# Two streams of expert tiles: the largest expert alone in one, the others by rising size in the other, with other row sizes and load order

## The diff under test

Stream A has 16 tiles and only the largest expert (or, where that has fewer, what is beyond the table's end); stream B has 23 and all others, from the smallest up. The order is four A tiles, B and A in turn up to tile 27, then eleven B tiles. Only the largest expert is guessed. The first B tile's weights are loaded once the routing is known, all four pieces ahead of the loop over tiles.

```diff
-NA = 20
+NA = 16
         def tile_of(k):
-            return nth(k) if stream(k) == 0 else NTI - 1 - nth(k)
+            return nth(k) if stream(k) == 0 else NA + nth(k)
@@ start of each feed-forward, GpSimd
-                if g == 1:
-                    early(1, 1, 0)
-                    early(1, 1, 1)
-                    early(1, 2, 0)
                 pool.wait_ge(S["rte"], g + 1)
                 bias(0)
                 pool.wait_ge(S["pfA"], 64 * (g + 1))
                 for piece in range(2):
                     weights(0, 1, piece)
                     weights(0, 2, piece)
...
                 for k in range(NX):
                     tokens(k)
...
-                    early(1, 1, 0)
-                else:
-                    early(1, 2, 1)
+                for layer in (1, 2):
+                    for piece in range(2):
+                        weights(LEAD, layer, piece)
                 for k in range(NTI + 1):
                     n = NTI * g + k
                     if k < NTI:
                         nx = after(k)
-                        if k == LEAD - 1:
-                            pool.wait_ge(S["pfB"], 64 * (g + 1))
-                            for piece in range(2):
-                                weights(LEAD, 1, piece)
-                                weights(LEAD, 2, piece)
                         pool.wait_ge(S["hmm"], 4 * n + 2)
                         if nx < NTI:
                             weights(nx, 1, 0)
...
-                    if g == 0 and k < 3:
-                        early(1, (1, 2, 2)[k], (1, 0, 1)[k])
                     if g == 0 and LAST_A < k <= LAST_A + 4:
...
-                        pool.dma_start(out=cols(dst), in_=rows(src)).then_inc(S[done], 16)
+                        pool.dma_start(out=dst, in_=src).then_inc(S[done], 16)
@@ opening, GpSimd
-            pool.wait_ge(S["lx3"], 16)
-            pool.dma_start(out=cols(wv_a), in_=rows(wvT)).then_inc(S["lwv"], 16)
-            pool.dma_start(out=cols(wo_a), in_=rows(woT)).then_inc(S["lwo"], 16)
+            pool.wait_ge(S["lx6"], 16)
+            pool.dma_start(out=wv_a, in_=wvT).then_inc(S["lwv"], 16)
+            pool.dma_start(out=wo_a, in_=woT).then_inc(S["lwo"], 16)
...
             pool.wait_ge(S["vtx"], 1)
-            for layer in (1, 2):
-                for piece in range(2):
-                    early(0, layer, piece)
+            early(1, 0)
+            early(1, 1)
+            normed()                     # waits until all of xn_d is stored
+            early(2, 0)
+            early(2, 1)
@@ vote: counted and decided one or two steps earlier
-                if t == 5:
+                if t == 3:
                     count(0, pb[4])
-                if p == 3:
+                if p == 2:
...
-                if i == 17:
+                if i == 16:
                     count(1, pb[0])
-                    if i == 17 and s == 4:
+                    if i == 16 and s == 4:
...
-                        early(0, 1, 0)
-                        early(0, 1, 1)
-                        early(0, 2, 0)
+                        early(1, 0)
+                        early(1, 1)
+                        early(2, 0)
@@ host: the six 1024 x 1024 matrices as (128, 8 * 1024), one row of 32 KB a partition
+    chunked = lambda w: np.ascontiguousarray(w.reshape(8, 128, D).transpose(1, 0, 2).reshape(128, 8 * D))
@@ routing, VectorE: the rank by comparison gives way to offsets for the second stream
-                v.tensor_tensor(sq(cmp), cols8(key), rows8(key), ALU.is_gt).then_inc(S["dv"], d.up())
...
+                v.tensor_tensor(sq(cmp), cols8(key), rows8(key), ALU.is_lt)
+                v.scalar_tensor_tensor(rt0[:, :], key[:, :], BIG, tls[:, :], ALU.is_gt, ALU.mult)
...
+                v.tensor_reduce(efl[:, :], sq(cmp), AX.X, ALU.add)
...
+                v.scalar_tensor_tensor(exo[:, :], efl[:, :], float(NA), oth[:, :], ALU.add, ALU.mult)
```

More of the change, by code:

```diff
@@ L29 @@
 NB = 4
-GC = 915
+GC = 599
 LEAD = 4
@@ L59, in build_nc @@
     x_in = din("x", (T, D))
-    wvT = din("wvT", (D, D))
-    woT = din("woT", (D, D))
+    wvT = din("wvT", (128, 8 * D))
+    woT = din("woT", (128, 8 * D))
     wg_d = din("wg", (D, NE))
@@ L64, in build_nc @@
     b2_d = din("b2", (NE, D))
-    wqT = din("wqT", (D, D))
-    wkT = din("wkT", (D, D))
-    wvbT = din("wvbT", (D, D))
+    wqT = din("wqT", (128, 8 * D))
+    wkT = din("wkT", (128, 8 * D))
+    wvbT = din("wvbT", (128, 8 * D))
     wbT = din("wbT", (D, NH))
@@ L72, in build_nc @@
     convw_d = din("convw", (128, 104))
-    woutT = din("woutT", (D, D))
+    woutT = din("woutT", (128, 8 * D))
     ident_d = din("ident", (128, 128))
@@ L95, in build_nc @@
         vlg, vkey, veq, vmx = [sbuf(f"v{i}", (128, 8), F32) for i in range(4)]
-        guess = sbuf("guess", (128, 2), F32)
-        gidx = sbuf("gidx", (128, 2), U32)
+        guess = sbuf("guess", (128, 1), F32)
+        gidx = sbuf("gidx", (128, 1), U32)
         convw_s = sbuf("convw_s", (128, 104), F32)
@@ L124, in build_nc @@
         gmx, gsm, gi, pr1, pr2 = [sb(f"gs{i}", (128, NT), F32) for i in range(5)]
-        tls, key, par, exo, efl, eup, rnk, gbon = [sb(f"ge{i}", (128, 8), F32) for i in range(8)]
-        cmp, sam = [sb(f"gm{i}", (128, 64), F32) for i in range(2)]
+        tls, key, oth, exo, efl, eup, gbon = [sb(f"ge{i}", (128, 8), F32) for i in range(7)]
+        cmp = sb("gm0", (128, 64), F32)
+        rt0 = sb("gr0", (128, 8), F32)
+        t0, wrp = [sb(f"gw{i}", (128, 1), F32) for i in range(2)]
+        pj = sb("gpj", (128, 40), F32)
         tcj, tck = [sb(f"gj{i}", (128, NTI * 8), F32) for i in range(2)]
@@ L130, in build_nc @@
         oh8 = sb("oh8", (8, 40), BF16)
-        posf, sj, sr, plo, pp, pq = [sb(f"gp{i}", (128, 2 * NT), F32) for i in range(6)]
+        posf, sj, sr, sjw, pp, pq = [sb(f"gp{i}", (128, 2 * NT), F32) for i in range(6)]
         pc1, pc2, pc3, hib, lob, srb, sjb = [sb(f"gb{i}", (128, 2 * NT), BF16) for i in range(7)]
@@ L287, in build_nc @@
         names = (
-            *[f"lx{i}" for i in range(8)], "ldi", "ldo", "ldw", "ldcv", "ldsut", "ldg", "ldb2", "ldk", "lwv", "lwo", "pfA", "pfB",
+            *[f"lx{i}" for i in range(8)], "ldi", "ldo", "ldw", "ldcv", "ldsut", "ldg", "ldb2", "ldk", "lwv", "lwo", "pfA",
             "zm", "oz", "dv", "bar",
@@ L322, in _ @@
             sp.dma_start(out=ioc_s[:, :], in_=ioc_d).then_inc(S["ldo"], 16)
+            sp.wait_ge(S["lwo"], 16)
+            sp.dma_start(out=convw_s[:, :], in_=convw_d).then_inc(S["ldcv"], 16)
             sp.dma_start(out=gcon[:, :], in_=gcon_d).then_inc(S["ldk"], 16)
-            sp.dma_start(out=convw_s[:, :], in_=convw_d).then_inc(S["ldcv"], 16)
             sp.wait_ge(S["zm"], 1)
@@ L1076, in elect @@
                 v.wait_ge(S["dv"], d.n)
[L1077 to L1086, removed]
+                v.tensor_reduce(vmx[:, 0:1], vkey[:, :], AX.X, ALU.max).then_inc(S["dv"], d.up())
+                v.wait_ge(S["dv"], d.n)
+                v.scalar_tensor_tensor(vlg[:, :], vkey[:, :], vmx[:, 0:1], io8,
+                                       ALU.is_equal, ALU.mult).then_inc(S["dv"], d.up())
+                v.wait_ge(S["dv"], d.n)
+                v.tensor_reduce(guess[:, :], vlg[:, :], AX.X, ALU.add).then_inc(S["dv"], d.up())
+                v.wait_ge(S["dv"], d.n)
                 v.tensor_scalar(gidx[:, :], guess[:, :], 128.0, ioc_s[:, 0:1], ALU.mult, ALU.add).then_inc(S["vtx"], 1)
@@ L1111, in ffn @@
                 v.memset(tsame[:, :], 0.0)
[L1112 to L1117, removed]
+                v.tensor_copy(iob[:, 0:128], gcon[:, 455:583])
+                v.tensor_copy(iob[:, 128:167], gcon[:, 384:423])
+                v.tensor_copy(hib[:, :], gcon[:, 423:455])
+                iota8, iota39 = gcon[:, 583:591], gcon[:, 384:423]
+                v.tensor_copy(pj[:, 0:NTI], iota39)
+                v.tensor_scalar(gbon[:, :], iota8, guess[:, 0:1], 2.0 * BIG,
+                                ALU.is_equal, ALU.mult).then_inc(S["dv"], d.up())
                 v.wait_ge(S["dv"], d.n)
-                v.tensor_tensor(key[:, :], key[:, :], gcon[:, 895:903], ALU.subtract).then_inc(S["dv"], d.up())
-                v.wait_ge(S["dv"], d.n)
-                v.tensor_tensor(gbon[:, :], gbon[:, :], key[:, :], ALU.add).then_inc(S["dv"], d.up())
+                v.tensor_tensor(gbon[:, :], gbon[:, :], iota8, ALU.subtract).then_inc(S["dv"], d.up())
                 v.wait_ge(S["dv"], d.n)
@@ L1178, in ffn @@
                 sq = lambda x: x[:, :].rearrange("p (a b) -> p a b", b=8)
-                odd4 = gcon[:, 911:915].unsqueeze(1).broadcast_to([128, 8, 4])
                 v.scalar_tensor_tensor(key[:, :], cnt, 8.0, gbon[:, :], ALU.mult, ALU.add).then_inc(S["dv"], d.up())
                 v.wait_ge(S["dv"], d.n)
-                v.tensor_tensor(sq(cmp), cols8(key), rows8(key), ALU.is_gt).then_inc(S["dv"], d.up())
+                v.tensor_tensor(sq(cmp), cols8(key), rows8(key), ALU.is_lt)
```

(84 more changed lines are left out.)

## The computation

```python
x = x + attn_a(layernorm(x), w_qkv, w_o)          # softmax(axis=1) over 1 head: all ones
x = x + ffn(layernorm(x), Wg, W1, b1, W2, b2)     # "feed-forward 0"
x = x + attn_b(layernorm(x), Wq, Wk, Wv, ...)
x = x + ffn(layernorm(x), Wg, W1, b1, W2, b2)     # "feed-forward 1"

def ffn(xm, Wg, W1, b1, W2, b2):                  # 8 experts, D = 1024, H = 2048
    probs = softmax(xm @ Wg)
    topk_p, topk_i = top_k(probs, 2)              # each token goes to two experts
    # per expert e: relu(xs @ W1[e] + b1[e]) @ W2[e] + b2[e], times the probability,
    # added into the token's row
```

## The kernel as it stood

| what | value |
|---|---|
| median of 3 runs | 2474.31 us |
| profiled execution, its own time | 2479.11 us |
| span of its slowest core (core 0) | 2477.3 us |
| spans of cores 1 to 7 | 2425.9, 2391.7, 2397.3, 2374.0, 2388.9, 2398.0, 2402.3 us |
| TensorE matmul busy, core 0 | 2009.5 us (81%) |
| queue of GpSimd (software_dynamic) | 158.66 MB, 36.2% of 16 engines |
| idle of TensorE ended by DMA, layer 1 and 2 of the experts | 38.2 and 14.8 us (wA), 32.6 and 39.5 us (wB) |

### One profiled run, no edit

One profiled execution on the slowest core, in us unless ns is written; L12 is line 12 of the kernel. 1 busy time (PEld: TensorE's weight loads), 2 busy tenths in 40 slices (PEclk: granted clock), 3 DMA queues, 4 the chain that ended last, 5 costly groups with the idle time before them and its releaser, 6 DMA issues.

```text
span 2477.3 us, 53811 instructions; the slowest of 8 cores (2374.0 to 2477.3 us)
## 1 busy us (share of the span) xinstructions
PE 2009.5 (81%) x20619; PEld 1556.1 (63%) x20714; DVE 883.9 (36%) x2304; ACT 711.2 (29%) x1743; POOL 849.8 (34%) x995
## 2 busy tenths in 40 slices
PE   1316999999779637999999999987339999999986
PEld 1215677777547416888888888875137777777763
DVE  4741222222112113456555565554342222222221
ACT  3511111111101104445555555543201211111110
POOL 0013455545234211233232222332135445455421
PEclk9558999999889778999999999997569999999998
DMA  9498422234982792011011010015462332837554
GB/s 223 87 240 155 87 54 53 53 55 75 171 142 49 133 195 37 10 48 40 31 53 40 31 52 31 23 35 124 96 142 48 57 55 53 180 62 146 100 103 94
DMA packets 94872, 214.40 MB, mean 87 GB/s; under 512 B 52304, under 2 KB 53520, under 8 KB 89504
## 3 DMA queue, kind: packets, MB, share of 16 engines
q0 software_dynamic: 77808, 158.66, 36.2%
q1 hardware_dynamic: 16816, 52.29, 6.3%
HBM read 1448.79 MB, written 66.58 MB: 612 GB/s over the span
## 4 chain that ended last, share of the span: by engine, by line
PE 68%; DMA 16%; DVE 6%; issue 4%; ACT 4%; another core or an unknown queue 1%; POOL 1%; DVEq 0%; POOLq 0%; SPq 0%; ACTq 0%
PE pb L455 20%; PE pb L478 20%; PE pb L718 5%; PE pb L515 5%; DMA wB<-w2f,ix 4%; PE pb L733 3%; PE pbt L698 2%; DMA wB<-w1f,ix 2%; DMA mix<-woT 2%; DMA xn_d<-mix 2%; PE pb L469 1%; PE pbt L438 1%; PE pb L629 1%; DMA wA<-w2f,ix 1%; PE pb L635 1%
## 5 line engine op out<-in xcount | busy, mean ns | idle before, releaser
L1317 DVE TENSOR_SCALAR mix<-pb,b1c 128x128 bf16<-128x128 f32 x624 | 175.9, 345 | 486.6 <-PE pb L455 486.5
L455 PE MATMUL pb<-mix,wA 128*128 128x128 bf16 x5120 | 306.7, 224 | 40.5 <-DMA wA<-w1f,ix 38.2
L455 PEld LDWEIGHTS pb<-mix,wA 128*128 128x128 bf16 x5120 | 303.0, 101 | 50.4 <-issue 42.3
L849 ACT ACTIVATE mix<-pb,b1c 128x128 bf16<-128x128 f32 x624 | 177.9, 367 | 470.7 <-PE pb L455 470.7
L455 PE MATMUL pb<-mix,wB 128*128 128x128 bf16 x4864 | 286.1, 222 | 32.7 <-DMA wB<-w1f,ix 32.6
L478 PE MATMUL pb<-wB,mix 128*128 128x512 bf16 x1178 | 274.1, 392 | 45.0 <-DMA wB<-w2f,ix 39.5
L455 PEld LDWEIGHTS pb<-mix,wB 128*128 128x128 bf16 x4864 | 282.5, 99 | 42.8 <-issue 34.5
L478 PE MATMUL pb<-wA,mix 128*128 128x512 bf16 x1240 | 279.5, 384 | 20.8 <-DMA wA<-w2f,ix 14.8
L837 ACT ACTIVATE mix<-pb,gy 128x512 f32<-128x512 f32 x78 | 53.6, 688 | 749.4 <-PE pb L478 749.4
L1304 DVE TENSOR_SCALAR mix<-pb,gy 128x512 f32<-128x512 f32 x78 | 58.6, 751 | 570.0 <-PE pb L478 570.0
L478 PEld LDWEIGHTS pb<-wB,mix 128*128 128x128 bf16 x1216 | 119.0, 101 | 200.0 <-issue 73.9
(11 more groups left out here) (318 smaller groups left out, 2916.3 us busy)
## 6 DMA issues: line engine op xcount, KB each, us to landing
wB<-x SPq DMA_DIRECT2D x8, 1024.0 KB, 19.5
out<-wB SPq DMA_DIRECT2D x4, 2048.0 KB, 37.5
Crtile<-out SPq DMA_DIRECT2D x16, 512.0 KB, 3.6
Crr<-out SPq DMA_DIRECT2D x16, 512.0 KB, 4.9
out<-Crr SPq DMA_DIRECT2D x16, 512.0 KB, 2.6
xn_d<-mix SPq DMA_DIRECT2D x16, 256.0 KB, 11.9
xn_d<-Cx3n SPq DMA_DIRECT2D x16, 256.0 KB, 3.1
mix<-wvT POOLq DMA_DIRECT2D x1, 2048.0 KB, 29.6
```

Of the source, the lines that this page charges most:

```text
L455: i = pe.matmul(pb[q][:, cc * 128:(cc + 1) * 128], w1[:, o:o + 128], xT[k % 2][:, c * 128:(c + 1) * 128], start=(c == 0), stop=(c == 7))
L849: i = act.activation(hT[k % 2][:, m * 128:(m + 1) * 128], pb[q][:, cc * 128:(cc + 1) * 128], AF.Relu, bias=b1c[k % NB][:, m:m + 1])
L1317: i = v.tensor_scalar(hT[k % 2][:, m * 128:(m + 1) * 128], pb[q][:, cc * 128:(cc + 1) * 128], b1c[k % NB][:, m:m + 1], 0.0, ALU.add, ALU.max)
```

## Expected

TensorE was taken to set the pace at 15.14 us a tile on core 0, except for late weights: 2474 - 110 - 21 + 68 + 10 - 14 - 4 = 2403 us, lowered to 2395, range 2350 to 2430.

## Timing with the edit

The kernel now needs 0.66% less time.

The changed kernel took 2464.96 us (median of 11 runs), the kernel before 2476.59 us (median of 11 runs); the ratio is 0.9934, with an interval of 0.9914 to 0.9954. So it is faster by 0.7%, where 3% was forecast, and outside the range of 2350 to 2430 us. The profiled execution of the changed kernel took 2460.02 us, its slowest core 2458.3 us.

A forecast was written before the change was run, and what follows sets the result against it.

The forecast's parts named there:

- the term of 10 us: Layer b's matrices, now loaded during the eleven B tiles, and small experts following each other may add 10 us.
- the last step: From core 0 to the chip: other cores, 50 to 100 us faster before, would end near core 0.
- the shorter routing: Routing: its shorter form was to save 4 us in all.
- The removed waits, 110 + 21 us on core 0: Late expert changes and ends of both feed-forwards: 110 us of idle time go in all, plus 21 at feed-forward 1's end.
- The double switch: Core 0, 620.27 to 745.22 us: both streams fetch a new expert at once, four tiles taking 64 us over 60.6.
- Tile 1's queue, 34 us a feed-forward: Tile 1's load, which moves nothing, now queues behind four pieces at 11 us each: 34 us more per feed-forward, 68 together.
- The 8 us taken off at the end: Likeliest total put at 2395 us instead of 2403, as pieces may go faster when nothing else is moved.
- The opening, 14 us: Opening: only half the guessed weights now stand ahead of the xn_d stores; with an earlier vote, 14 us saved.
- The strongest way to a slower kernel: A core with many one-tile experts starves B at every switch, six times a feed-forward, ending at 2490 us; slower 0.05.

## Looking back

### Why the prediction was wrong, and where it was right

The change makes the kernel 0.7% faster (ratio 0.9934, 0.9914 to 0.9954), where 2395 us, 3% less, was forecast.

**The main cause of the measured outcome** is that savings and new waits of like size meet, and not on all cores alike. The new order of the experts removes the late switches, the fetches of new experts in the last third and at the end of each feed-forward; they cost 126 us on core 0 but only 68 on core 1. In their place stand earlier switches and loads behind layer b's matrices, 40 us on core 0 and 55 on core 1. And on every core the change adds two waits of 39 to 48 us, where the kernel before had 3 to 12: tile 1 of each feed-forward waits for a load that moves nothing, because it stands in GpSimd's queue behind four pieces of 2 MB for the other stream. With these empty loads left out and all else as changed, the slowest of cores 0 to 3 went from 2500.7 to 2420.8 us on one chip (the kernel before: 2526.2), and cores 4 to 7 went from 2414 to 2430 us to 2327 to 2342 us.

What each effect was worth can be read from the starts of each tile's first transposes, as time above 15.14 us a tile, both feed-forwards together. It counts the idle time and what the layers behind it took longer:

| us | forecast | core 0 | core 1 |
|---|---|---|---|
| late switches and ends, removed | -131 | -126 | -68 |
| first tiles, after less before | +68 | +57.5 | +57 |
| other switches and layer b's matrices, after | +10 | +40 | +55 |
| sum | -53 | -29 | +44 |

**The step that failed** is the term of 10 us for small experts behind one another and for the matrices of layer b, and with it the last step, from core 0 to the chip. The term measured 40 us on core 0, which ended at 2430.9 us and not at 2403, and 55 us on core 1. The last step said that the other cores "lose fewer waits and gain the same queueing", and so end near core 0. Nobody had added them up, but adding up alone would not have saved the forecast: at the prediction's own prices core 1 comes to 2425.9 - 68 + 68 + 10 - 14 - 4 = 2418 us, inside the range. It ended at 2458.3 us, 32.4 above its own time before. The missing 40 us are 45 for that term, 5 for the opening and the stretch between the feed-forwards (12.8 us gained of 18), less 11 for the queue. Core 3 went up by 55.6 and core 4 by 49.5 us. A chip is as fast as the core that the change serves worst, and that was not the one I had read.

**What the 10 us were in fact.** Of the 55 us on core 1, 36.5 are switches between early experts (10.0 in the first feed-forward, 26.5 in the second) and 18.4 are the matrices. The prediction took it that 30.3 us between two tiles of one stream nearly cover a switch; in the second feed-forward of core 1 two switches came in a row, the DMA engines stayed busy for 90 us on end, and TensorE waited 7.23, 7.23 and 4.44 us. The matrices are the same queueing once more: they are loaded during the eleven tiles of one stream, and empty loads of wB stand behind them. At each of two such places TensorE waited 5.5 to 7.5 us on every core, the short wait beside it counted in. The stretch between the feed-forwards is 6.5 to 12.9 us shorter on cores 0, 1 and 4. It may be that layer b starts with its weights in place; no run took that part by itself, nor the shorter routing.

**The removed waits, 110 + 21 us on core 0, came out near the forecast, in part by luck.** The double switch, where both streams fetch a new expert at once, was read as four tiles in 124.95 us, 64 us above their pace. But five layers 1 start in that stretch of the kernel before, at 620.11, 635.25, 655.61, 699.62 and 729.92 us, the third of them in halves:

```profile
620.11 7.31 PE L455 MATMUL pb<-mix,wA 128*128 128x128 bf16 x128
...
635.25 7.31 PE L455 MATMUL pb<-mix,wB 128*128 128x128 bf16 x128
...
655.61 6.14 PE L455 MATMUL pb<-mix,wA 128*128 128x128 bf16 x64 [5.06 <-DMA wA<-w1f,ix]
668.58 6.47 PE L455 MATMUL pb<-mix,wA 128*128 128x128 bf16 x64 [6.83 <-DMA wA<-w1f,ix]
...
699.62 7.31 PE L455 MATMUL pb<-mix,wB 128*128 128x128 bf16 x128
...
729.92 7.31 PE L455 MATMUL pb<-mix,wA 128*128 128x128 bf16 x128
```

So it cost 124.95 - 75.7 = 49 us. The ends of the two feed-forwards cost 49 and 28 us, where 46 and 21 were counted, and 126 us stand against 131. The mechanism was right: all of these waits are gone. By falling instead of rising sizes core 0 waited 79.7 us in the last part of feed-forward 0, against 12.9 with rising sizes (each kernel on another chip), and took 2547.5 us.

**Tile 1's queue, 34 us a feed-forward, was right in its mechanism and nearly in its size**: TensorE's wait grew by 35.4 and 37.1 us on core 0 and by 36.0 and 34.9 on core 4. What was left out is that the kernel before let tiles 3 and 4 wait too, behind single pieces (7.93 and 2.62 us on core 0), and that these waits go; so the first tiles cost 57.5 us more and not 68. The 8 us taken off at the end, as pieces might go faster when nothing else is moved, had no ground: the four pieces and the empty load took 53 us, 13 us a piece where 11 were counted. With the pieces issued one behind each tile, the same bytes held tile 1 of core 4 for 5.4 us and a later tile for 7.9, and the kernel took 0.963 to 0.969 of the time before. In the Trainium skill, the page "DMA: Bandwidth & Descriptors", section "Queues, rings and completion order", says that each DMA engine takes turns between the queue rows it has work for, each with a ring of its own. By that rule only work of another queue takes turns with the four pieces, and the trace agrees for their own: the empty load, 191.40 us on core 1, was complete 47.88 us later, behind them. Whether a load from another queue would have passed them, no run here shows.

**The opening, 14 us, was half right.** It gave 11.6 us on core 0, 3.1 on core 1 and 1.5 on core 4. The stores of xn_d no longer wait behind 8 MB, but the first tokens then wait 33 to 38 us for the second half of the guessed weights. Wo landed 4.6 to 8.5 us earlier on cores 0, 2, 5 and 6, which gained 8.5 to 14.4 us in the opening, and at most 2.5 us earlier on the other four, which gained 5.9 us or less. Row sizes and load order changed together there, and no run parts them.

**The strongest way to a slower kernel**, a core that starves at every switch and ends at 2490 us, did not come about in that size: core 1 had five such waits of 2.2 to 7.2 us, 36.5 us with the longer layers behind them.

### What to carry to other kernels

A transfer that moves nothing still has a place in its queue and costs its wait: before large loads are put together ahead of a loop, look who issues into the same queue next and who waits for it, and leave the empty ones out or spread the large ones. (Here the first three may be left out only where the guessed expert fills at least four tiles.) Work the sum out for every core that could become the slowest, not for the slowest of before alone, and count the tiles of a stretch by the starts of their layers. Where a stream switches its weights, put the switches where two of its tiles have another stream's tile between them, and count what two switches close together still cost.

### What the runs showed of the hardware that I had not expected

- Four pieces of 2 MB (bf16, read as f32), issued within 5 us, and an empty load behind them were complete after 53 us, about 13 us a piece, on a core whose DMA engines were busy for 0.96 of that stretch.
- The first of layer b's four 1024 x 1024 matrices landed 16.8 to 20.4 us after its issue with rows of 4 KB and 16.9 to 19.1 us with rows of 32 KB, over the eight cores: the long rows were not faster.
- Chips differ, and here by die. On the two chips of the experiments the kernel before took 1.6 and 2.3% longer than on that of the first measurement, all of it on cores 0 to 3. Layer 1 of an undisturbed tile had a median of 7.31 us on core 1 in the first trace of the changed kernel and 7.45 us for the same kernel on the last chip.
